# A gated state-space layer behind a mixture of experts: in-projection and Silu moved from the sequence loop to the tiles of the combine

## The edit

In the combine TensorE now multiplies each turned tile by all 640 columns of `win_T` (f32), ScalarE takes Silu of z, and both results are stored in high and low parts, with the row itself: a row of `sd` grows from 384 to 1408 words. The square root of the layer norm is taken for four tiles at once, and the normed tile lags five tiles behind. In the loop fp32r products of the one-hot matrix with the stored parts write P_X, P_BC and Z directly; `xpos`, its copy, the tanh of z and `zs` are gone. The gate's product, times the inverse norm, is taken by VectorE straight from Z, where GpSimd did it; the residual row is picked into the accumulation of the out-projection, and ScalarE copies the sum to `h3`. The taps of the three column groups alternate, and the product that makes `sbc` follows later in the order. The pipeline's out-projection lies a step later.

```diff
+        XBC, WS = CONV, 2 * CONV + 2 * DI + D
+        SR, GRP, LAG = 3, 4, 5
+        NG = (NTILE + GRP - 1) // GRP
+        srow = up_w.rearrange("p q w -> p (q w)")[:, 0:SR * (2 * XBC + 2 * DI)].rearrange("p (q w) -> p q w", q=SR)
...
-        sd = nc.dram_tensor("sd", [RR, 3 * D], F32, kind="Internal").ap()
+        sd = nc.dram_tensor("sd", [RR, WS], F32, kind="Internal").ap()
...
-        xpos = take([P, 2, T])
...
-        zs = take([P, 2, CH, DI])
...
-                    sp.dma_start(rows[:, :, 0:2 * D], xrow_r[:, q:q + 1].rearrange("p a j d -> p a (j d)").bitcast(F32)).then_inc(
-                        S[f"row_st{q}"], 16)
-                    sp.dma_start(rows[:, :, 2 * D:3 * D], h2[:, q:q + 1, :]).then_inc(S[f"row_st{q}"], 16)
-
-            rolling(sp, combine_sp, NTILE, 4, 3)
+            for k in range(NTILE):
+                rows = sd.rearrange("(n p) d -> p n d", p=P)[:, k, :]
+                sp.wait_ge(S["g_lo"], k + 1)
+                sp.dma_start(rows[:, 0:WS - D], srow[:, k % SR, :].bitcast(F32)).then_inc(S[f"row_st{k % 4}"], 16)
+                sp.dma_start(rows[:, WS - D:WS], hrows[:, k, :]).then_inc(S[f"row_st{k % 4}"], 16)
...
-                    sp.dma_start(rows_r[:, r:r + 1, :].bitcast(F32), sd.rearrange("(b v) d -> v b d", v=V)[:, bass.ds(k, 1), :]).then_inc(
-                        S[f"ring{r}"], 16)
+                    rows = sd.rearrange("(b v) d -> v b d", v=V)[:, bass.ds(k, 1), :]
+                    wait_past(sp, "k_p", 2 * (k - 1))
+                    sp.dma_start(xb_r[:, r % 2:r % 2 + 1, :].bitcast(F32), rows[:, :, 0:2 * XBC]).then_inc(S[f"xr{r % 2}"], 16)
+                    wait_past(sp, "k_out", k - 3)
+                    sp.dma_start(zh_r[:, r:r + 1, :].bitcast(F32), rows[:, :, 2 * XBC:WS]).then_inc(S[f"ring{r}"], 16)
...
-                    pool.wait_ge(S["k_yf"], i + 1)
-                    pool.wait_ge(S["k_zs"], i + 1)
-                    wait_past(pool, "k_tr", i)
-                    g.tensor_tensor(gated, y[:, s], zs[:, s], ALU.mult).then_inc(S["k_gt"], 1)
...
-                ready = k - 1 if k < NTILE else NTILE
-                if ready >= 1 and b < B and (b + 1) * V <= ready * P:
-                    pe.wait_ge(S["g_cx"], ready)
-                    pe.wait_ge(S["n_sum"], NX)
-                    while b < B and (b + 1) * V <= ready * P:
+                if k >= 1:
+                    j = k - 1
+                    pe.wait_ge(S["g_cx"], k)
+                    if k == 1:
+                        pe.wait_ge(S["n_sum"], NX)
+                    wait_past(pe, "g_lo", j - 1)
+                    mm(bank[2 + j % 2][:, 0:XBC], xT[:, j * P:k * P], win_T[:, DI:NZX], start=True, stop=True).then_inc(S["g_p"], 1)
+                    wait_past(pe, "g_z", 2 * j - 3)
+                    mm(bank[5 + j % 2][:, 0:DI], xT[:, j * P:k * P], win_T[:, 0:DI], start=True, stop=True).then_inc(S["g_p"], 1)
+                    while b < B and (b + 1) * V <= k * P:
                         last = mm(bank[4][0:V, b * H:(b + 1) * H], xT[:, b * V:(b + 1) * V], windt_T[:, :], start=True, stop=True)
...
-                        last = mm(OUT[:, 2 * P + c * P:2 * P + (c + 1) * P], hot_r[:, q, c * P:(c + 1) * P].bitcast(F32),
-                                  rows_r[:, q, 2 * D:3 * D].bitcast(F32), start=True, stop=True)
...
+                    for c in range(CH):
+                        mm(OUT[:, c * D:(c + 1) * D], hot_r[:, q, c * P:(c + 1) * P].bitcast(F32), zh_r[:, q, 2 * DI:2 * DI + D].bitcast(F32),
+                           start=True, stop=False)
+                        for n in range(2):
+                            last = mm(OUT[:, c * D:(c + 1) * D], gT[:, n, c * P:(c + 1) * P], wout_T[:, n, :], start=False, stop=(n == 1))
+                    last.then_inc(S["k_out"], 1)
...
-                    mm(P_BC[:, 0:T], rows_r[:, q, 0:D], hot_r[:, q, :], start=True, stop=False)
-                    mm(P_BC[:, 0:T], rows_r[:, q, D:2 * D], hot_r[:, q, :], start=False, stop=True)
...
                     for c in range(2):
-                        last = mm(P_X[:, c * T:(c + 1) * T], win_T[:, DI + c * P:DI + (c + 1) * P], xpos[:, s, :], start=True, stop=True)
+                        for part in range(2):
+                            last = mm(P_X[:, c * T:(c + 1) * T], xb_r[:, s, part * XBC + c * P:part * XBC + (c + 1) * P], hot_r[:, q, :],
+                                      start=(part == 0), stop=(part == 1))
...
-                    mm(P_BC[:, 0:T], win_T[:, 2 * DI:2 * DI + P], xpos[:, s, :], start=True, stop=True).then_inc(S["k_p"], 1)
+                    for part in range(2):
+                        last = mm(P_BC[:, 0:T], xb_r[:, s, part * XBC + DI:(part + 1) * XBC], hot_r[:, q, :], start=(part == 0), stop=(part == 1))
...
                     for c in range(CH):
-                        last = mm(Z[:, c * DI:(c + 1) * DI], xpos[:, s, c * P:(c + 1) * P], win_T[:, 0:DI], start=True, stop=True)
+                        for part in range(2):
+                            last = mm(Z[:, c * DI:(c + 1) * DI], hot_r[:, q, c * P:(c + 1) * P], zh_r[:, q, part * DI:(part + 1) * DI],
+                                      start=(part == 0), stop=(part == 1))
...
-            def combine_act(m, r, valid):
...
-            rolling(act, combine_act, NTILE, 4, 3)
+            for k in range(GRP, NTILE + LAG + 1):
+                g, j, x = (k - 1) // GRP, k - LAG - 1, k - LAG
+                if k % GRP == 0 and k < NTILE or k == NTILE:
+                    e = min((g + 1) * GRP, NTILE)
+                    act.wait_ge(S["n_var"], NX + e)
+                    a.activation(g_sd[:, g * GRP:e], g_agg[:, g * GRP:e, 1], ACT.Sqrt, bias=eps_ln[:, :]).then_inc(S["g_sq"], 1)
+                if j >= 0:
+                    act.wait_ge(S["g_p"], 2 * j + 1)
+                    if j >= SR:
+                        act.wait_ge(S[f"row_st{(j - SR) % 4}"], ROWS_BEFORE[(j - SR) % 4] + 32 * ((j - SR) // 4 + 1))
+                    a.copy(srow[:, j % SR, 0:XBC], bank[2 + j % 2][:, 0:XBC]).then_inc(S["g_hi"], 1)
+                    act.wait_ge(S["g_p"], 2 * j + 2)
+                    wait_past(act, "g_lo", j - 1)
+                    a.activation(silu_z[:, j % 2, :], bank[5 + j % 2][:, 0:DI], ACT.Silu).then_inc(S["g_z"], 1)
+                if 0 <= x < NTILE:
+                    act.wait_ge(S["g_tx"], x + 1)
+                    a.copy(xT[:, x * P:(x + 1) * P], bank[x % 2][:, 0:P]).then_inc(S["g_cx"], 1)
+                if j >= 0:
+                    act.wait_ge(S["g_z"], 2 * j + 1)
+                    a.copy(srow[:, j % SR, 2 * XBC:2 * XBC + DI], silu_z[:, j % 2, :]).then_inc(S["g_z"], 1)
...
-                    a.copy(hsb[:, s].rearrange("p c d -> p (c d)"), OUT[:, 2 * P:4 * P]).then_inc(S["k_hgc"], 1)
...
-                    a.activation(tanh_z.rearrange("p c n -> p (c n)"), Z[:, :], ACT.Tanh).then_inc(S["k_zt"], 1)
...
-                    a.copy(xpos[:, s, :], P_BC[:, 0:T]).then_inc(S["k_xg"], 1)
...
+                    a.copy(h3[:, bass.ds(i * CH * P, CH * P)], OUT[:, 0:CH * D]).then_inc(S["k_fin"], 1)
...
-            def combine_dve(m, r, valid):
...
+            for k in range(NTILE + LAG + 2):
+                new, q = k < NTILE, k % 4
+                j, i = k - LAG, k - LAG - 2
+                if new:
+                    dve.wait_ge(S[f"ga{q}"], 32 * (k // 4 + 1 + (NX + 3 - q) // 4))
+                    v.scalar_tensor_tensor(out=hrows[:, k, :], in0=yg[:, q, 0, :], scalar=gates[:, k:k + 1, 0], in1=hrows[:, k, :],
                                            op0=ALU.mult, op1=ALU.add).then_inc(S["g_ha"], 1)
+                if 0 <= j < NTILE:
+                    wait_past(dve, "g_tx", j - 1)
+                    dve.wait_ge(S["n_rs"], j // GRP + 1)
+                    v.tensor_scalar(x2[:, j % 2, :], hrows[:, j, :], g_agg[:, j, 0:1], g_rs[:, j:j + 1], ALU.subtract, ALU.mult).then_inc(S["g_x"], 1)
+                if new:
                     dve.wait_ge(S["g_ha"], k + 1)
+                    v.scalar_tensor_tensor(out=hrows[:, k, :], in0=yg[:, q, 1, :], scalar=gates[:, k:k + 1, 1], in1=hrows[:, k, :],
                                            op0=ALU.mult, op1=ALU.add).then_inc(S["n_sum"], 1)
+                if i >= 0:
+                    dve.wait_ge(S["g_hi"], i + 1)
+                    v.tensor_tensor(srow[:, i % SR, XBC:2 * XBC], bank[2 + i % 2][:, 0:XBC], srow[:, i % SR, 0:XBC].bitcast(F32), ALU.subtract)
+                if new:
                     dve.wait_ge(S["n_sum"], NX + k + 1)
+                    v.bn_stats(g_bns[:, k % 2, :], hrows[:, k, :]).then_inc(S["n_bn"], 1)
+                if i >= 0:
+                    dve.wait_ge(S["g_z"], 2 * i + 2)
+                    v.tensor_tensor(srow[:, i % SR, 2 * XBC + DI:2 * (XBC + DI)], silu_z[:, i % 2, :],
+                                    srow[:, i % SR, 2 * XBC:2 * XBC + DI].bitcast(F32), ALU.subtract).then_inc(S["g_lo"], 1)
+                if new:
                     dve.wait_ge(S["n_bn"], NX + k + 1)
```

(100 more changed lines are left out.)

215 lines of the change are left out of this document (78 added, 137 removed).

## What the kernel has to compute

```python
h = h + _L0_ffn_ref(_layernorm(h), ...)            # 8 experts, top 2
h = h + _L1_attn_ref(_layernorm(h), ...)
h = h + _L1_ffn_ref(_layernorm(h), ...)

# _L1_attn_ref: D_MODEL 128, D_INNER 256, D_STATE 64, 4 heads of 64, 4 taps
zxbcdt = z_seq @ W_in.T                            # 256 z, 384 xBC, 4 dt
z, xBC, dt_raw = ...
dt = softplus(dt_raw + dt_bias)
xBC = silu(_causal_dwconv(xBC, conv_w, conv_b))    # 4 taps along time
x, Bm, Cm = ...
y, _ = _ssd_scan(x * dt, A * dt, Bm, Cm)
y = y + x * D
rms = norm(y, axis=-1, keepdims=True) * 256 ** -0.5
y = norm_w * (y / (rms + EPS))
y = y * silu(z)
return y @ W_out.T
```

## Baseline

| | before |
|---|---|
| median of three runs | 1110.35 us |
| profiled execution | 1111.62 us, span 1109.9 us |
| mean granted TensorE clock | 0.945 |
| TensorE (PE) busy | 956.1 us, 86% |
| VectorE (DVE) busy | 932.1 us, 84% |
| ScalarE (ACT) busy | 699.5 us, 63% |
| GpSimd (POOL) busy | 842.0 us, 76% |
| DMA | 95.33 MB, mean 86 GB/s |

### Its profile

How to read it: one execution, slowest core, us unless ns; L and a number is a source line. 1 busy time by engine, 2 the same in 40 slices (tenths; PEclk the granted TensorE clock), 3 DMA queues, 4 the chain that set the end, 5 groups by cost and what they waited for, 6 DMA issues and landing times. The chain is left out here.

```text
span 1109.9 us, 27353 instructions
## 1 busy us (share of the span) xinstructions
PE 956.1 (86%) x6319; PEld 838.0 (76%) x6319; DVE 932.1 (84%) x2599; ACT 699.5 (63%) x2017; POOL 842.0 (76%) x1180
## 2 busy tenths in 40 slices
PE   7894799899523359999999999999999999997998
PEld 4353698888522248899999999999999999996676
DVE  7898467677577759999999999999999999998786
ACT  7642455555322246777777777777777777775886
POOL 5570366676377638999999999999999999996553
PEclk9999999999855559999999999999999999999999
DMA  8223279999534410000000000000000000000244
GB/s 226 61 87 135 74 257 340 324 341 322 169 110 132 133 37 19 18 19 16 18 18 18 18 18 18 18 18 18 18 18 16 18 17 17 18 18 6 76 113 114
DMA packets 89092, 95.33 MB, mean 86 GB/s; under 512 B 9426, under 2 KB 75132, under 8 KB 89052
## 3 DMA queue, kind: packets, MB, share of 16 engines
q1 hardware_dynamic: 84252, 85.05, 23.8%
q0 software_dynamic: 4800, 9.84, 3.7%
HBM read 25.37 MB, written 24.90 MB: 45 GB/s over the span
## 5 line engine op out<-in xcount | busy, mean ns | idle before, releaser
L1517 DVE SCALAR_TENSOR_TENSOR late<-bank,tap_col,late 128x255 f32<-128x255 f32 (+2 forms) x384 | 154.9, 473 | 0.0
L525 POOL DMA_INDIRECT early<-xd,slot_row x82 | 79.2, 966 | 61.0 <-DVE slot_row L1351 42.1
L1507 DVE SCALAR_TENSOR_TENSOR late<-bank,tap_col,late 128x255 f32<-128x255 f32 (+2 forms) x192 | 92.1, 480 | 9.4 <-ACT late L1132 4.8
L525 POOL DMA_INDIRECT early<-yd,pos_u x68 | 64.5, 949 | 30.4 <-issue 15.2
L604 POOL TENSOR_TENSOR late<-late 128x512 f32<-128x512 f32 x64 | 81.7, 1276 | 5.1 <-DVE late L1555 3.4
L1052 ACT ACTIVATE early<-bank,up_w 128x256 f32<-128x256 f32 x164 | 68.6, 473 | 18.4 <-PE bank L749 18.3
L759 PE MATMUL bank<-down_w,early 128*128 128x128 f32 x656 | 79.6, 275 | 0.0
L784 PE MATMUL bank<-ident,early 128*128 128x128 f32 x34 | 15.2, 448 | 71.3 <-ACT xT L1075 56.7
L759 PEld LDWEIGHTS bank<-down_w,early 128*128 128x128 f32 x656 | 76.5, 192 | 0.0
L1124 ACT ACTIVATE late<-bank,bias_col,tap_col 128x256 f32<-128x256 f32 x64 | 36.1, 565 | 63.9 <-PE bank L915 63.8
L616 POOL TENSOR_TENSOR late<-late 128x512 f32<-128x512 f32 x64 | 66.7, 1043 | 8.2 <-DVE late L1484 5.3
(11 more groups left out here) (298 smaller groups left out, 3367.5 us busy)
## 6 DMA issues: line engine op xcount, KB each, us to landing
up_w<-arena SPq DMA_DIRECT2D x41, 514.0 KB
down_w<-arena SPq DMA_DIRECT2D x41, 448.0 KB, 4.6
out<-late SPq DMA_DIRECT2D x32, 256.0 KB, 2.3
rows_r<-sd SPq DMA_DIRECT2D x64, 102.0 KB
yd<-early SPq DMA_DIRECT2D x41, 128.0 KB, 4.2
sd<-up_w SPq DMA_DIRECT2D x34, 128.0 KB
late<-late SPq DMA_DIRECT2D x64, 64.0 KB, 1.9
hd<-down_w SPq DMA_DIRECT2D x16, 136.0 KB
```

The lines of the kernel that those rows point to most:

```text
L525: g.indirect_dma_start(out=dst, out_offset=None, in_=src, in_offset=bass.IndirectOffsetOnAxis(ap=rows, axis=0)).then_inc(S[sem], 16)
L1507: v.scalar_tensor_tensor(out=acc[:, s, 2, j:T], in0=P_BC[:, 0:T - j], scalar=tap_col[:, 2, TAPS - 1 - j:TAPS - j], in1=acc[:, s, 2, j:T], ...
L1517: v.scalar_tensor_tensor(out=acc[:, s, n, j:T], in0=P_X[:, n * T:(n + 1) * T - j], scalar=tap_col[:, n, TAPS - 1 - j:TAPS - j], in1=acc[:, ...
```

## Timing with the edit

Change in run time: +15.7%.

The changed kernel takes 1284.78 us (median of four runs, 1282.88 to 1289.1), against 1110.93 us for the kernel before (now of four runs): a ratio of 1.1566, 95% interval 1.152 to 1.1612. It is slower by 174 us. The profiled execution has a span of 1287.3 us against 1109.9 us, and a mean granted TensorE clock of 0.886 against 0.945.

A forecast was written before the change was run, and what follows sets the result against it. The prediction took TensorE as the loop's bound before and VectorE after: 1110 us, less 44 us in the loop, plus 27 us in the combine, gives 1093 us, range 1070 to 1117 us.

The forecast's parts named there:

- What bounds the kernel before: Sequence loop: TensorE, 99% busy, sets the pace of a 9.33 us step, VectorE at 95% and GpSimd at 94%.
- eight new products: Loop, TensorE: eight fp32r products replace three projections of 2.7 us and two of the picking, 1.2 us for all.
- 7.9 us busy a step: Loop: TensorE falls to about 7.9 us a step with the new products.
- What VectorE gets: Loop, VectorE: one product of 0.67 us dropped, taps 0.3 us cheaper, gate about 0.2 us dearer.
- the 8.1 us of the forecast: Loop: VectorE's work a step falls from 8.8 us busy to 8.1 us.
- VectorE becomes the bound, with gaps and waits a step of 8.65 us: Loop: VectorE's 8.1 us plus gaps and waits give a step of about 8.65 us, 44 us saved.
- The combine: Combine: a tile goes from 2.35 to about 2.9 us, and with the drain 27 us are lost.
- slower tiles: Combine: 34 tiles, each 0.55 us longer, cost 19 us more.
- the term for the drain: End of the combine: draining the longer lag and the larger last store costs some 8 us.
- The estimate of 2 us for what a tile adds to the stores: Combine: a tile stores 721 KB instead of 197 KB, adding roughly 2 us of all DMA engines at 340 GB/s.
- The prediction's strongest way to a slower kernel: Loop step stays near 9.1 us (15 us saved), combine loses 40 us: 1135 us; chance of slower 0.17.
- the ring of stores: Combine: a three-deep ring of stores holds a tile to 3.3 us, 40 us lost.

The follow-up runs named there:

- both repairs: The changed kernel with the one-hot cast ahead of the tanh and the taps of B and C first: 1200.28 us, ratio 1.0774.

## Afterwards

### Why the prediction was wrong

The main cause of the 174 us is the order of the loop, not its work. Each step of the loop has nine tap instructions of the convolution on VectorE, three for each of three column groups. With the groups alternating, three instructions could start only behind all nine taps: ScalarE's tanh of B and C, the cast of the next one-hot matrix, which stood behind that tanh on ScalarE, and the dt product, TensorE's product of the one-hot matrix with the dt values, with the rest of TensorE's stream behind it. A step grew from 9.45 to 11.57 us, 133.6 us over 63 steps; the combine takes 36.6 us more and the end 7.2 us. With the cast alone moved ahead of the tanh, the changed kernel took 1199.4 us in place of 1284.8 us. The alternating taps, with their waits and the later place of the product that makes `sbc`, put into the kernel before, made it take 1268.7 us in place of 1114.0 us.

- **What bounds the kernel before.** The prediction read TensorE at 99% busy as the bound, with VectorE and GpSimd close behind. That the loop is full was right. That an engine's relief would shorten it was not. The prediction counted eight new products and estimated 1.2 us for all; there are ten, and they took 0.72 + 0.47 + 0.65 = 1.8 us a step at full clock, where the three projections had taken 2.7 us. TensorE was forecast at 7.9 us busy a step (the terms named give 9.24 - 2.7 + 1.2 = 7.7), and in a step at full clock it was 9.0 us. The step grew all the same. (The length of a step before was read as 9.33 us from a count of instructions; from cast to cast it is 9.45 us.)
- **What VectorE gets.** The prediction counted 0.7 us a step less: the z product gone, cheaper taps, a dearer gate. By the lengths of the instructions this was right. The taps took 3.59 us in place of 3.93 us, the gate 0.87 us where the two narrower products that left had taken 0.61 us, and the lengths of VectorE's instructions in a step add up to 9.10 us, against 9.82 us before. But the sum started from VectorE's busy time, and that fell only from 8.9 to 8.6 us, not to the 8.1 us of the forecast: neighbours in the stream overlap, by 0.9 us in the step before and by 0.5 us after. And in the step of 12.0 us VectorE stood idle for 3.4 us.
- **"VectorE becomes the bound, with gaps and waits a step of 8.65 us".** This is the step that failed. It added up engines and put 0.5 us for all waits, where the mean step of 11.57 us has 2.9 us above VectorE's 8.6 us of work, and it didn't follow what must come behind what. The diff had it in plain sight: the wait of tanh on tap 9 in place of tap 3, that of the dt product likewise, and the cast behind that tanh. The PSUM bank `P_BC` holds the B and C columns that the taps read and also receives the dt product, and the kernel lets the dt product wait for the last tap of B and C. The Trainium skill, PSUM — Partial Sum Buffer, section "PSUM bank collisions raise a hardware error", asks for this: waits are to guard PSUM by bank and quadrant of partitions, by bank in the simple version, and not by address. The kernel's waits are by bank and agree; no run left them out. From the last tap to the dt product it was 1.28 us in the changed kernel, over the tanh and the cast, and 0.14 us with the cast moved ahead.
- **A second cost behind the first.** With the cast moved ahead of the tanh, with the taps of B and C put first, and with both, the step stayed at 10.1 to 10.3 us and the kernel at 1196 to 1200 us. VectorE's product that makes `sbc` had been moved behind statistics, reciprocal and gate. The small DMA that starts from it then held TensorE's product of C and B by 0.5 us and through it VectorE. And the product itself took 1.06 us in place of 0.42 us where it ran beside a GpSimd product. With it back behind the taps, and the taps of B and C first, the kernel took 1170.8 us at 9.90 us a step, with most of the DMA's wait and all of the extra length gone; how much each of the two cost is not shown. A last wait, of the cast on the out-projection, in a one-hot ring of four, was worth little: without it the kernel took 1165.3 us, 9.69 us a step, with VectorE busy for 8.7 us of it and 0.6 us of waiting that goes back to the small DMA. So none of the kernels with the new projections went below the 9.45 us of the kernel before. What holds the step 0.2 us above it stays open.
- **The clock.** The forecast took full clock in the loop for granted. Of 62 steps of the changed kernel the 22 with a granted clock of 1.00 took 10.9 us on average and the 40 with a lower one 12.0 us. So of the 133.6 us some 91 us are the order at full clock, (10.89 - 9.45) x 63, and the other 43 us came with the clock; in the step looked at, the lower level came after TensorE had idled for 1.6 us for the cast. With the cast moved, the windows of the loop had 1.00.
- **The combine.** Forecast were 27 us more, 19 us for slower tiles and 8 us for the drain; measured are 36.6 us more until the first dt values. (The five other kernels with the new combine have 31.4 to 38.3 us more here.) The mechanism was right, and the term for the drain was too small. TensorE turns each of the 34 tiles once. From the first turn to the last it was 83.5 us before and is 105.1 us after, 21.6 us more for slower tiles. The first turn starts 9.7 us later, and from the last turn to the first dt values it takes 5.3 us more: 15 us for lag and drain and not 8 us. (The estimate of 2 us for what a tile adds to the stores is too high, as 524 KB at 340 GB/s are 1.5 us; the sum did not use it.) The timeline of the changed kernel near the end of the combine shows the pace:

```profile
416.12 1.65 PE L786 MATMUL bank<-win_T,xT 128*128 128x384 f32 x2
...
417.56 1.06 PE L788 MATMUL bank<-win_T,xT 128*128 128x256 f32 x2
...
418.41 0.55 PE L790 MATMUL bank<-windt_T,xT 128*68 128x4 f32 x4
...
418.83 0.45 PE L779 MATMUL bank<-ident,early 128*128 128x128 f32 x1
...
419.25 1.65 PE L786 MATMUL bank<-win_T,xT 128*128 128x384 f32 x2
```

  TensorE starts a tile every 3.13 us here and is 94% busy between 413 and 429 us, at a granted clock of 0.50. In most groups of four tiles one takes 4.13 us: there ScalarE loads its function tables twice, for the square root of four tiles and back for Silu, 1.28 us each time. These 17 loads, 22 us of ScalarE, had no term. DMA moved 225 GB/s, below the 340 GB/s that the page before shows at best, and was not the bound.
- **The other side.** The prediction's strongest way to a slower kernel was the right kind, waits between engines, with a step of 9.1 us and 1135 us. In the loop it supposed that waits eat the gain, not that a moved wait can lengthen every step: it kept 15 us of gain where 133.6 us were lost. Its 40 us for the combine came near the 36.6 us, though not by the ring of stores that it named, since ScalarE's casts into that ring waited for TensorE's products (35.4 us in all).
- **The end.** From the last dt values to the end it took 7.2 us more, which no term had. The pipeline's out-projection lies a step later in the changed kernel, but no run shows that as the cause: the kernels with this pipeline needed 112.4 to 118.9 us from there, and the kernel before with the alternating taps 110.9 us, against 111.7 us without them.

### What to carry to other kernels

In a software pipeline whose engines are all full, a step is at least as long as its longest ring of waits, and the busy time of the fullest engine is only a lower bound (here 9.0 us of TensorE at full clock and 8.6 us of VectorE, in a step of 11.57 us): for each reordered instruction, write down what waits for it and what stands behind that on its engine's stream, once around the loop. Interleaving independent chains on one engine can make the group shorter (0.34 us a step here), and delays the first result that others wait for to the end of the group (2.1 us here), so put first what others wait for. In such a ring, an instruction that needs nothing new, such as a cast, must not stand behind one that waits. When an instruction moves, look also at what runs beside it in its new place: its length can change.

### What the runs showed of the hardware that was not expected

- VectorE's product that makes `sbc` (128x256, f32) took 0.41 to 0.46 us in all 193 cases in which it didn't overlap GpSimd's product of 128x512 (1.04 us), and 0.97 to 1.29 us in all 109 cases in which it started while that one ran. In 9 cases it started first: it kept its 0.42 us, and GpSimd's product took 1.10 to 1.14 us. (Counted between 600 and 1000 us of all eight kernels.)
- The small copy of C's rows, 64 KB on SyncE's queue, landed 1.9 us after its issue where the load of `zh_r` (170 KB) had been issued 3.2 us ahead, and 3.4 to 3.5 us where it had been issued 1.2 us ahead (medians; the first in the kernel with both repairs, the second in the two kernels with the product back behind the taps). The Trainium skill, DMA: Bandwidth & Descriptors, section "Queues, rings and completion order", states that a DMA engine consumes the descriptors of a queue in ring order; these times agree, though no run separated the two queues.
- In the changed kernel the cast that the dt product waits for ended at 744.72 us and the dt product started only at 745.25 us, 0.53 us later; with the cast moved ahead, it started 0.14 us behind the last tap. In the kernel's code four further waits stand behind that for the cast in TensorE's stream, and that for the tap is the last of them, which may be the reason. But with both repairs it was 0.33 us behind the cast, with the same waits, and no run tried it.
- The granted clock was below 1.00 in stretches in which TensorE was busy for most of the time. In the loop, where it had been 1.00 with TensorE 99% busy, it was 0.95 between 700 and 770 us with TensorE 84% busy. In the combine it was 0.50 between 413 and 429 us with TensorE 94% busy, behind tiles in which it had idled up to 1.2 us at a time.
